# TensorE multiplies a constant into an unused bank while the first batch of the second cross-attention is gathered

**Profiler page.** The page is one execution under the profiler, slowest core; times in us unless marked ns, Lnnn a source line. Parts: engine busy times, 40 slices in busy tenths (PEclk is TensorE's granted clock), DMA queues, the critical chain, the costliest instruction groups (busy, mean ns, idle before and its releaser), DMA issues.

```text
span 1224.0 us, 18372 instructions
## 1 busy us (share of the span) xinstructions
PE 917.9 (75%) x5494; PEld 709.8 (58%) x5494; DVE 635.0 (52%) x1542; ACT 449.7 (37%) x940; POOL 547.4 (45%) x620
## 2 busy tenths in 40 slices
PE   3578888858969999999895037685959897899920
PEld 2467777745447777777673014352626686688810
DVE  6769999968524443323231334555553479433322
ACT  4559888933513333333232012122131422122200
POOL 7246566454044555555442773566300232433245
PEclk9679999979569999999998567787778999999965
DMA  8830000039024555555776532232100300223233
GB/s 249 206 73 2 0 0 0 1 109 387 1 61 129 145 149 144 150 143 149 232 128 207 198 98 78 68 117 73 52 0 15 106 2 1 69 87 87 78 95 129
DMA packets 65642, 122.88 MB, mean 100 GB/s; under 512 B 10176, under 2 KB 41408, under 8 KB 65440
## 3 DMA queue, kind: packets, MB, share of 16 engines
q1 hardware_dynamic: 48336, 74.84, 18.8%
q0 software_dynamic: 17232, 47.08, 15.3%
HBM read 80.59 MB, written 32.37 MB: 92 GB/s over the span
## 4 chain that ended last, share of the span: by engine, by line
PE 47%; DVE 19%; issue 14%; POOL 6%; DMA 5%; ACT 4%; SPq 2%; another core or an unknown queue 2%; DVEq 0%; POOLq 0%; ACTq 0%
PE bank L885 8%; PE bank L1369 6%; PE bank L1890 4%; DVE ptl L610 3%; POOL yg L2081 3%; PE bank L864 3%; PE bank L1390 3%; PE bank L1872 2%; PE bank L1824 2%; PE bank L1307 2%; DVE rhid L1148 2%; PE bank L420 2%; PE bank L874 2%; DVE nmax L602 2%
## 5 line engine op out<-in xcount | busy, mean ns | idle before, releaser
L1220 POOL DMA_INDIRECT xg<-xn_rows,rowid x160 | 151.5, 947 | 178.9 <-PE bank L874 113.5
L885 PE MATMUL bank<-wres,xgt 128*128 x640 | 175.1, 397 | 10.8 <-DVE xgt L1141 2.8
L2081 POOL DMA_INDIRECT yg<-y_rows,slot x128 | 124.7, 974 | 87.6 <-issue 38.0
L885 PEld LDWEIGHTS bank<-wres,xgt 128*128 128x128 f32 x640 | 111.0, 193 | 50.7 <-issue 41.9
L1141 DVE COPY xgt<-bank 128x512 f32<-128x512 f32 x80 | 55.3, 692 | 149.4 <-PE bank L874 109.8
L538 ACT ACTIVATE prob<-bank,nmax 128x256 f32<-128x256 f32 x256 | 111.7, 511 | 8.0 <-DVE nmax L602 8.0
L420 PE MATMUL bank<-consts,prob 128*128 128x128 f32 x512 | 83.7, 288 | 34.9 <-DVE ptl L610 32.3
L602 DVE TENSOR_REDUCE nmax<-bank 128x2 f32<-128x512 f32 x128 | 87.6, 685 | 17.2 <-PE bank L407 16.7
L528 ACT ACTIVATE pth<-bank 128x512 f16<-128x512 f32 x128 | 80.1, 626 | 33.1 <-PE bank L420 32.9
L906 PE MATMUL bank<-wres,rhidt 128*128 x320 | 83.8, 385 | 5.8 <-ACT rhidt L994 5.8
L610 DVE TENSOR_TENSOR ptl<-bank,pth 128x512 f16<-128x512 f32 x128 | 87.0, 680 | 1.0 <-ACT pth L528 0.8
(11 more groups left out here) (262 smaller groups left out, 1978.5 us busy)
## 6 DMA issues: line engine op xcount, KB each, us to landing
y_rows<-yb SPq DMA_DIRECT2D x80, 256.0 KB
kst<-khl SPq DMA_DIRECT2D x32, 224.0 KB, 5.3
wres<-in_w SPq DMA_DIRECT2D x2, 3072.0 KB, 17.4
wres<-in_w SPq DMA_DIRECT2D x1, 6144.0 KB, 34.6
wres<-in_w SPq DMA_DIRECT2D x4, 1536.0 KB
y_rows<-yb SPq DMA_DIRECT2D x39, 128.0 KB
xn_rows<-xn SPq DMA_DIRECT2D x8, 512.0 KB, 4.9
xg<-xn_rows,rowid POOLq DMA_INDIRECT x199
```

The source lines that it names most:

```text
L885: mm = pe.matmul(bank[2 + i % 2][:, s * DIM:(s + 1) * DIM], xgt0[:, i % 2, s, c, :], w[:, c], start=(c == 0), stop=(c == CH - 1), skip_gro ...
L1220: nc.gpsimd.indirect_dma_start(out=xg0[:, i % XG0, s, :], out_offset=None, in_=xn_rows0, in_offset=bass.IndirectOffsetOnAxis(ap=rowid0[:, ...
L2081: nc.gpsimd.indirect_dma_start(out=yg0[:, t % CG, k, :], out_offset=None, in_=y_rows0, in_offset=bass.IndirectOffsetOnAxis(ap=slot0[:, t, ...
```

**Starting point.**

- median of three runs: 1222.35 us (1221.93 to 1222.44)
- the profiled execution: 1225.74 us, span 1224.0 us
- TensorE busy: 917.9 us, 75% of the span
- VectorE busy: 635.0 us, 52%
- ScalarE busy: 449.7 us, 37%
- GpSimd busy: 547.4 us, 45%
- chain that ended last: TensorE 47%, VectorE 19%, issue 14%, GpSimd 6%
- mean granted TensorE clock: 0.869 of full speed

**Task.**

```python
x = x + tanh(g_xattn[0]) * L0_xattn(layernorm(x), ctx, ctx)
x = x + tanh(g_ffn[0]) * L0_ffn(layernorm(x), ...)      # 8 of 32 experts
x = x + tanh(g_xattn[1]) * L1_xattn(layernorm(x), ctx)  # below
x = x + tanh(g_ffn[1]) * L1_ffn(layernorm(x), ...)      # 2 of 8 experts

# L1_xattn: encoder_hc = layernorm(x), decoder_hq = ctx
Sim = (hc @ w1)[:, :, None] + (hq @ w2)[:, None, :] + einsum('bid,bjd->bij', hc * w3, hq) + b_sim[0]
A = softmax(Sim, axis=2)
hq_hat = einsum('bij,bjd->bid', A, hq)
Batt = softmax(max(Sim, axis=2), axis=1)
hc_bar = einsum('bi,bid->bd', Batt, hc)[:, None, :]
out = concatenate([hc, hq_hat, hc * hq_hat, hc * hc_bar], axis=-1) @ W_qv + b_qv
```

**Modification.** At the start of the cross-attention's stream on TensorE, after its two waits for parameters and before the first wait for `xn`, 62 products are issued. Each multiplies the 128x128 identity by 512 columns of the attention's band mask, both fp32 and both long in place, into bank 2. Nothing reads what they write; the transposes of the first batch write the bank after them. No semaphore is added, and no other engine's code is changed.

```diff
+WARM = 62
...
             pe.wait_ge(A["wq"], 16)
             pe.wait_ge(A["par"], 64)
+            for n in range(WARM):
+                pe.matmul(bank[2][:, :], ident, band_f32[:, 0:512], start=True, stop=True)
             for b in range(BATCH):
                 transposes(b)
                 scores(b)
```

**Outcome.** New time over old: 1.0177, so slower.

| | before | after |
|---|---|---|
| median of ten runs | 1222.27 us (1215.01 to 1228.80) | 1246.61 us (1237.78 to 1258.37) |
| span of the profiled execution | 1224.0 us | 1241.4 us |
| TensorE busy | 917.9 us, 75% | 975.1 us, 79% |
| mean granted TensorE clock | 0.869 | 0.884 |

The change made the kernel slower: the ratio of after to before is 1.0177, with a 95% interval of 1.0142 to 1.0212. The mean clock rose, as TensorE was kept busy, and the time rose all the same.

What follows compares the result with a forecast made beforehand. GpSimd's gathers, through VectorE's first xn, were taken to bound the changed place, not TensorE. A full clock saves at best 2.6 us, partly swallowed by VectorE's wait; likeliest gain 0.6 us, so 1221.7 us, range 1218.9 to 1224.4 us.

Steps and rivals of the forecast that it cites:

- The step that failed: TensorE's idle time before the cross-attention's transposes: 62 products at 0.86 to 0.885 us take 53.2 to 54.9 us and fit.
- The gathers and xn: Start of the cross-attention: GpSimd's gathers set when VectorE has written the first xn, ending TensorE's 57.15 us idle; change moves nothing.
- The clock: TensorE behind the 62 products: idles 2.3 to 4.0 us, transposes, idles 2.09 us; the clock falls about there.
- forecast bound of 2.6 us: Most a full clock saves: transposes from 1.94 to about 1 us, first 3.4 us of scores to 1.7 us.
- The wait of VectorE: Behind the first score tile VectorE stands still 7.69 us, for a reason TensorE doesn't set; may swallow part of the gain.
- The rival: TensorE's stream held up, products end near 721 us, transposes 5 us late, about 1224.8 us; slower by over 0.2%: 0.16.

**Why the prediction was wrong.**

**The measured cause.** The added products do not end before the first transposes, and they are what delays them. Each fp32 product is two records in the trace. Run beside GpSimd's back-to-back gathers, TensorE took 92 us for the 62 products: 88 of their 124 records ran 0.43 us apart, 16 came 2.80 us apart from 693.67 us on, and the last 20 followed from 737.07 us, once the gathers had stopped. With the gathers held back until the products had ended, all 124 took 53.38 us. With the change left as it is and the gathers paused early, at 711.90 us in place of 731.69 us, TensorE was released at 717.09 us in place of 737.07 us. In the change the first transposes of the cross-attention thus start 34.8 us later (counted from the feed-forward's end), 11.5 us come back within the first batch's scores, and the span ends 20.8 us later by the same count. The ratio was 1.0177 (1.0142 to 1.0212).

**The step that failed** was the sum for whether the products fit into the idle time: "62 take 53.2 to 54.9 us and end between 712.2 and 713.9 us". It took a product's price from two groups of eight records, beside the second of which gathers had only just begun again, and used it for 124 records in a row beside gathers. The price itself was right where no gathers ran, 53.38 us. What was wrong is that it held beside gathers, where the products took 92 us.

**The gathers and xn.** The prediction said that the change moves nothing in the gathers or in the time at which VectorE has written xn, and that was right: xn of the first batch was done at 712.72 us, 57.0 us after the feed-forward's end, as before. It lay there for 35 us until TensorE had finished with the products.

**The clock.** The prediction expected TensorE to idle 2.3 to 4.0 us before the transposes and 2.09 us behind them, and the clock to fall about there. The first idle time never came, and the transposes ran at full clock, in 1.04 us in place of 1.94 us. The second came, 2.19 us, and the clock was at 0.50 from 752 to 754 us, in the first score tile. From the transposes' start to the last maximum it took 12.25 us. With no late signal and the transposes at the low clock, in the kernel before with its gathers paused after the fifth tile, it took 13.85 us. So the warmer clock is worth 1.6 us here, inside the forecast bound of 2.6 us, and far less than the delay. The Trainium skill, "TensorE: Matmul & The Clock Gate", section "Part 1: The HAM clock gate (the "warmup" mystery)", has TensorE at 1.2 GHz after idling and at 2.4 GHz once it has been busy; the trace agrees, with a granted clock of 0.50 in the long idle before the change and 1.00 at the transposes behind the products.

**The wait of VectorE.** Before the change VectorE stood still for 7.69 us before the second maximum of the batch's scores, and the prediction put this down to a reason that TensorE doesn't set. That was wrong. TensorE's signal for that score tile is recorded 6.7 us after the tile had ended, and with the gathers paused the wait was gone. So signals of TensorE were late beside gathers before any product was added, and the wait that shows it stood in the profile of the kernel before. The Trainium skill, "Perfetto Trace Analysis", section "Tensor Engine Instruction (MATMUL, LD_WEIGHTS)", says that a product's end in the profile is an estimate and that its signal goes out and spreads only after it, outside the reported window. The trace agrees: what a product's row showed as done at 725.58 us became visible to VectorE at 732.28 us.

**The rival** that the prediction named, that TensorE's longer stream is itself held up as VectorE was, had the right direction and a part of the mechanism. It was mis-sized: it put the delay of the transposes at 5 us and the time at 1224.8 us, where the delay was 34.8 us. It took one wait of 7.69 us as the whole price, but the hold-up lasted until the gathers had stopped.

**Work or number.** 62 products of 32 columns, with a sixteenth of the columns, still made the kernel slower (1.0112), and so did 40 products of full size (1.0099), although both were over by 691.3 us. There the transposes ran on time, and ScalarE learned of it 23 us late, 6.7 and 6.4 us after the gathers had stopped. With ten products of full size no difference was measured (1.0011, from 0.9973 to 1.0048), and the transposes' signal came at once. The 62 short products have fewer columns than these ten, 1984 against 5120, so the columns multiplied are not the cause. That it is the number of records still pending when the signal follows them fits all runs, but is argued: the ten were also over earliest.

**What stays open** is which path is narrow. These runs show records and signals of TensorE late beside a string of gathers and at once without it. VectorE is touched as well: in the change, two of its sums over rows that wait only for its own sum before them started 2.1 and 2.8 us after it, where before they followed 0.53 us apart. So a backlog of TensorE's alone can't be all. Gathers as such are not enough either: in the feed-forward of the kernel before, from 610 to 640 us, GpSimd issues them in pairs, two in 3.6 us, and TensorE is busy for 28.9 of 30 us with its signals 0.01 us behind their rows. Code loading does not explain it: in the change, between 655 and 745 us, the trace has one transfer of instructions, at 708.75 us, and the hold-up neither begins nor ends there. The runs do not show where records and signals wait, why 119 short records ran before the hold-up and 88 long ones, or whether the profiler's own recording takes part: every execution timed here comes with a recorded span and clock, so none is known to have run without it. For the numbers 119 and 88 there is an argument only. The Trainium skill, "Advanced Engine Details and Errata", section "Engine Queue Depths", gives TensorE a queue of 64. A load and a product to each record, that is 32 records as an estimate from that page; the last 32 of the 88 would then have been queued already when the hold-up set in, at about 680 us. The run with short products was held from 680.2 us, which would agree if short records did not wait in the queue; no run here shows the queue itself.

**What to carry to other kernels.**

Work that fills an engine's idle time is not free when another engine's gathers run at the same time. Before adding it, look whether signals are already late there, which shows as a wait of a consumer put down to "remote" or "issue" long after its producer's row has ended. Here ten products were not seen to cost anything, 40 cost 1.0% and 62 cost 1.8%, so less of it, over long before the signal that matters, is the safer choice. A gather string that runs ahead of need can delay what is needed now; pausing it moved the late signals to a later wait here and gained nothing.

**What the runs showed of the hardware.**

- Beside GpSimd's back-to-back indirect gathers (one in 1.25 us), TensorE's signals came 6.7 and 11.8 us late with few records ahead of them, and 23 us late behind 80 records of full size or 124 short ones. Without gathers beside them, the signals of the same score tiles came 0.01 to 0.02 us after the tile's row.
- TensorE was held at one record in 2.80 us, for records of 0.43 us and at the end for records of 0.18 us, and came free 5.2 and 5.4 us after the last gather's row had ended, with a DMA share of 0.00 for the last 3.7 us. Plain loads beside it, 285 GB/s on average over 23 us, did nothing of the kind.
- VectorE showed it too: in the change, two of its row sums for the first batch started 2.8 us apart, at 715.39 and 718.18 us, where before they started 0.53 us apart.
